# Four instead of five threshold levels in the rounding of the second matmul's input

### What is the reference?

```python
def activation_quant(x):
    scale = 127.0 / jnp.clip(jnp.max(jnp.abs(x), axis=-1, keepdims=True), EPS_Q, None)
    return jnp.clip(jnp.round(x * scale), -128, 127) / scale
...
h = bitlinear(x, norm1_w, w1)                     # 1024 -> 4096
h = act_scale * jnp.square(jax.nn.relu(h)) + act_bias
y = bitlinear(h, norm2_w, w2)                     # 4096 -> 1024
...
x = _layernorm(x + _L0_ffn_ref(x, ...), axis=-1)
```

### What was edited?

In the rounding of the second map's input, the count of thresholds goes over 0.5, 1.5, 2.5 and 3.5 and no longer over 4.5. So the helper emits three of the line-882 instructions for a chunk where it emitted four. The rounding of the first map's input (three levels) is as it was.

```diff
     def emit_chunkSV(tp_, k):
         tq2, tf2 = quant_round(
             xq2o[k % 3], t2f[:, k * 1024:(k + 1) * 1024],
             stat["m2"][:, tp_:tp_ + 1], it2s[itp[0]], f2s[0], g2s[0],
             d2s[0], 1024,
             (Sst[tp_]["tok_t2"][k], Sst[tp_]["tm2"], F(f"it{itp[0]}"),
-             F(f"xq2o{k % 3}")), levels=5)
+             F(f"xq2o{k % 3}")), levels=4)
```

### Where does the old version spend its time?

How to read it: one execution, slowest core, us unless ns; L and a number is a source line. 1 busy time by engine, 2 the same in 40 slices (tenths; PEclk the granted TensorE clock), 3 DMA queues, 4 the chain that set the end, 5 groups by cost and what they waited for, 6 DMA issues and landing times.

```text
span 3023.8 us, 19378 instructions; the slowest of 8 cores (3011.5 to 3023.8 us)
## 1 busy us (share of the span) xinstructions
PE 1381.3 (46%) x4270; PEld 439.9 (15%) x4270; DVE 1522.3 (50%) x1611; ACT 786.9 (26%) x1164; POOL 70.7 (2%) x128
## 2 busy tenths in 40 slices
PE   0666666666666640000004444445455444454553
PEld 0112222122122210000001111111111111111110
DVE  2223433433434434555403766666766766666665
ACT  0011011111111000000003544445454544445442
POOL 1000000000000001110000000000000000000000
PEclk9887877778778765555556766667767766677776
DMA  3310000000000015677790011111011011111111
GB/s 83 133 54 0 11 11 21 11 14 18 11 21 11 6 50 177 208 241 250 245 174 7 16 26 26 26 25 27 19 27 27 23 26 26 25 26 21 25 25 28
DMA packets 203436, 166.43 MB, mean 55 GB/s; under 512 B 173625, under 2 KB 178490, under 8 KB 199227
## 3 DMA queue, kind: packets, MB, share of 16 engines
q1 hardware_dynamic: 186716, 82.34, 10.5%
q0 software_dynamic: 16608, 82.85, 8.9%
HBM read 100.09 MB, written 29.36 MB: 43 GB/s over the span
## 4 chain that ended last, share of the span: by engine, by line
DVE 42%; issue 12%; PEldq 12%; DMA 12%; SPq 8%; ACT 8%; PEld 3%; DVEq 2%; ACTq 1%; POOLq 0%
PEldq L175 12%; DVE g2s L882 12%; DMA wqf<-w 8%; DVE Pb L656 5%; SPq L1010 5%; ACT d2s L875 3%; DVE f2s L872 3%; DVE xq2o L888 3%; DVE d2s L885 2%; SPq L837 2%; DVE wqb L804 1%; DVEq L175 1%; DVE st_mu L510 1%; SPq L830 1%; DMA xp<-sc_xp 1%
## 5 line engine op out<-in xcount | busy, mean ns | idle before, releaser
L980 PE MATMUL pj<-wq1T,xq1T 128*128 128x512 bf16 x1024 | 389.5, 524 | 594.4 <-DMA xq1T<-xq 340.7
L882 DVE SCALAR_TENSOR_TENSOR g2s<-d2s,g2s 128x1024 bf16<-128x1024 bf16 x288 | 352.9, 1225 | 37.5 <-issue 4.4
L1019 PE MATMUL yc<-wq2T,xq2Tc 128*128 128x512 bf16 x1024 | 291.0, 424 | 126.5 <-DMA xq2Tc<-xq2o 110.3
L980 PEld LDWEIGHTS pj<-wq1T,xq1T 128*128 128x128 bf16 x1024 | 113.7, 120 | 874.6 <-issue 843.1
L934 ACT ACTIVATE t<-xp 128x1024 f32<-128x1024 bf16 x16 | 16.9, 1056 | 522.4 <-PEq L175 476.9
L1019 PEld LDWEIGHTS yc<-wq2T,xq2Tc 128*128 128x128 bf16 x1024 | 105.2, 104 | 308.6 <-issue 236.7
L875 ACT ACTIVATE d2s<-f2s 128x1024 bf16<-128x1024 bf16 x64 | 67.6, 1056 | 305.1 <-DVEq L175 305.1
L598 PE MATMUL pj<-Wg,xnT 128*128 128x512 bf16 x288 | 110.4, 552 | 73.1 <-DVEq L175 73.1
L598 PE MATMUL yc<-Wg,xnT 128*128 128x512 bf16 x576 | 136.7, 380 | 2.9
L665 PE MATMUL pj<-Pb,s_winv 128*128 128x512 bf16 x198 | 98.4, 565 | 84.6 <-DVEq L175 84.6
L515 ACT ACTIVATE st_mu<-st_mu 128x1 f32<-128x1 f32 x34 | 6.9, 203 | 491.4 <-DVEq L175 491.4
(11 more groups left out here) (181 smaller groups left out, 2059.2 us busy)
## 6 DMA issues: line engine op xcount, KB each, us to landing
wqf<-w POOLq DMA_DIRECT2D x64, 512.0 KB, 4.1
wqf<-w POOLq DMA_DIRECT2D x16, 2048.0 KB, 11.9
wf<-W_in SPq DMA_DIRECT2D x8, 1536.0 KB, 7.1
xr<-x_own POOLq DMA_DIRECT2D x16, 512.0 KB, 4.0
sc_wq<-wqb SPq DMA_DIRECT2D x32, 256.0 KB, 2.2
sc_wq<-wqb SPq DMA_DIRECT2D x8, 1024.0 KB, 4.7
xq2Tc<-xq2o SPq DMA_TRANSPOSE x512, 2.3
out<-outb SPq DMA_DIRECT2D x16, 512.0 KB, 2.8
```

What stands on the lines that cost most here:

```text
L882: tn = sch.op("vector", (lambda lv: lambda e: e.scalar_tensor_tensor(gbuf[:, 0:width], dbuf[:, 0:width], 0.5 + lv, gbuf[:, 0:width], OP.is ...
L980: (lambda ss, dc, h: lambda e: e.matmul(pshalf("pj", h), xq1T[:, dc * 128:(dc + 1) * 128], wq1T[dc][:, ss * 1024 + h * 512: ss * 1024 + (h ...
L1019: (lambda k, q, oc, kb: lambda e: e.matmul(pshalf("yc1", oc), xq2Tc[kb][:, q * 128:(q + 1) * 128], wq2Tc[k * 8 + q][:, oc * 512:(oc + 1) * ...
```

### How fast was the old version?

| | before |
|---|---|
| time, median of 3 runs | 3028.07 us (3026.6 to 3031.79) |
| the profiled execution's own time | 3025.3 us |
| its span, slowest core | 3023.8 us (cores 3011.5 to 3023.8) |
| VectorE busy | 1522.3 us (50%) |
| TensorE busy, matmuls | 1381.3 us (46%) |
| ScalarE busy | 786.9 us (26%) |
| granted TensorE clock, 2200 to 2900 us | 0.69 |

### What was expected?

The prediction took VectorE's order in the 16-strip loop as the bound: four steps of 1.345 us a strip, 5.4 us, make 86 us over 16 strips, with up to 3 lost in the last; 3028 - 86 + 3, about 2945 us (2936 to 2964).

### What happened to the run time?

Run time went down by 2.7%.

| | before | after |
|---|---|---|
| median of 8 runs each | 3027.34 us (3021.69 to 3031.79) | 2943.69 us (2938.04 to 2952.52) |
| ratio, 95% interval | | 0.9725 (0.9711 to 0.9739) |
| span of the profiled execution, slowest core | 3023.8 us | 2938.7 us (cores 2926.2 to 2938.7) |
| VectorE busy, instructions | 1522.3 us, 1611 | 1444.4 us, 1547 |
| ScalarE busy | 786.9 us | 787.7 us |

What follows compares the result with a forecast made beforehand.

Steps and rivals of the forecast that it cites:

- Between two chunks VectorE runs without a gap, and what it does next was ready before: Loop over 16 strips: VectorE sets the pace; the line-1039 multiply's input is ready at 2315.08, the multiply starts at 2317.18.
- All four chunks of a strip count, 5.4 us: Second map's rounding: each chunk saves 1.345 us on the path, 5.4 us a strip, 86 us over 16 strips.
- ScalarE's slack shrinks from 2.1 to about 0.75 us, and is not used up: Before the line-1039 multiply: ScalarE keeps about 0.75 us of 2.1; running out in some chunks widens the range's upper side.
- In the last strip 2 to 3 us are lost, since the transposes pace it: Last strip, no superstrip beside it: transposes, about 10.2 us for eight, come to pace the chunks, losing 2 to 3 us.
- Denser work might bring TensorE to its lower clock, and it would then pace the chunks: Strongest way to slower: 32 matmuls take 14.4 us a chunk, +42 us, 22 saved, 3048 us; chance of slower 0.03.
- 86 us less 2 to 3 us: Whole forecast: 86 us saved over 16 strips, less the last strip's loss; 3028 - 86 + 3, about 2945 us.

### Why was the prediction right?

**The main cause: one VectorE instruction less in each of 64 chunks, on the engine whose order sets the pace.** The kernel went from 3027.34 to 2943.69 us (ratio 0.9725, 0.9711 to 0.9739), 83.7 us or 1.31 us for each instruction left out; such an instruction is 1.225 us long and stands 1.345 us from the next. That the place in VectorE's order counts, and not the work of the engine or the length of a chunk's own chain, was shown by moving the instruction: run behind the chunk's last instruction, with its result unread, it left VectorE the same work as before and let each chunk go to its transposes a step sooner, and the gain was 21 us, not 84 (ratio 0.9921). Chunks stood 13.58 us apart again. Only the fourth chunk of a strip gained, 1.33 us a strip, since no further chunk waits behind it: its transposes start about 0.2 us after its rounding, and the next strip's input is loaded behind them.

**"Between two chunks VectorE runs without a gap, and what it does next was ready before": right, but only there.** Inside a chunk it does wait: in every rounding, before and after, VectorE stands still for 1.30 us until ScalarE has the absolute value (median 1.305 us in both traces). So the order that sets the pace holds one ScalarE instruction too, and VectorE is busy for only 423.79 of 650 us in the loop after the change. The change leaves this wait as it was, and the forecast does not depend on it.

**"All four chunks of a strip count, 5.4 us": right.** The distance from the first to the last load of the strips' input, over 14 strips in which chunks are rounded, fell from 1273.0 to 1198.8 us on the mean of the eight cores, 5.30 us a strip. Three steps bring the next chunks forward, and the fourth brings the last transposes forward, behind which the load of the next strip stands on SyncE. The instruction that needs this load waited more than 0.2 us for it in all of 112 strips before (14 on each of the eight cores; 3.03 us on average) and in 110 of them after (2.03 us).

**"ScalarE's slack shrinks from 2.1 to about 0.75 us, and is not used up": right.** In the trace after, the sum of squares is done 0.76 us before the multiply that needs it (median 0.77 us, where it was 2.11). In 8 of 336 such places it was used up, and the multiply started 0.12 us after the sum. How thin that is was shown from both sides. A further ScalarE instruction of 1.06 us in each chunk cost nothing in the kernel before (ratio 1.0006, 0.9992 to 1.0019) and, by the distance between the loads, 1.07 us a strip in the kernel after. And a second compare-and-add taken away gave 3.72 us a strip where the first gave 5.30: the chunks beside a superstrip came 0.65 us closer and not 1.345, for the multiply then waited for ScalarE.

**"In the last strip 2 to 3 us are lost, since the transposes pace it": right.** That strip gained 3.3 us on the mean of the eight cores, so 2.1 of the 5.4 were lost (1.8 on core 0). On core 0 its 32 transposes ran without a gap (41.02 us), and VectorE waited 18.25 us for the matmuls behind them, 1.7 more than before.

**"Denser work might bring TensorE to its lower clock, and it would then pace the chunks": it did not come.** The mean granted clock of the cores was 0.695 to 0.699 before and 0.700 to 0.705 after, and the 16 matmuls of the second map beside the third chunk took 3.61 us in both traces. Over all its matmuls the mean was 424 ns before and 420 ns after.

The sum was 86 us less 2 to 3 us, and 15 x 5.30 + 3.3 = 82.8 us were read from the traces. It came out because the room that ScalarE and TensorE had was read at the place where the saving was to land, and because the one strip with another pace was counted by itself. SyncE's room inside the loop was given no number; it stood idle 3.57 us before the fourth chunk's transposes, and still 2.12 us after the change, so that it did not count for this step.

Two places of the Trainium skill stand beside these rows. The Trainium skill, "Perfetto Trace Analysis", section "Identifying the Most-Contended Engine", would have the engine with the highest occupancy optimized first; in the loop after the change (core 0, 2200 to 2850 us) VectorE is busy 423.79 of 650 us and ScalarE 338.27, so the Trainium skill and the result point to the same engine, but the moved instruction shows that busy time alone does not give the size: with the same VectorE work the kernel was 21 us faster. The Trainium skill, "VectorE: DVE Perf Modes", section "Rules for kernel authors", says of chained VectorE operations to minimize their number; the 64 instructions gave 1.31 us each, a little over their own length, and agree.

### What carries over to other kernels?

An instruction taken from the engine whose order sets the pace is worth its length plus the gap behind it, as long as every other engine keeps some slack at that place; read that slack before you multiply. Where it is nearly used up (here 0.76 us after the change), the next step is worth less, and work added to the other engine, free until then, begins to cost. Count strips with no overlapping partner by themselves: another queue may pace them.

### What did the runs show of the hardware that was not expected?

The transposes on SyncE were closer to the path than the profile's shares suggest. SyncE's part of the chain that ended last rose from 8% to 10% with the change. Over the 112 strips SyncE stood idle 3.57 us on average before the fourth chunk's transposes, 2.12 us with one step dropped and 0.79 us with two, though in 95 of the 112 VectorE's rounding still released them then. In the last strip, which no superstrip stretches, the queue did set the pace after the change: 32 transposes took 41.02 us on core 0, 1.28 us each, and the fourth chunk's started 2.1 us after its rounding on the mean of the eight cores, where they had started after 0.2 us before.
